# Where the large convolution matmuls stand among TensorE's small ones in a window-attention block

## The chip, the cores and the metric

The kernel runs on all 8 cores of one Trainium2 chip, the same program on each, on different parts of the image. The time is that of the slowest core, in device microseconds (us). The profile and the trace are of one execution. Engines are called TensorE (PE in the rows; its weight loads are PEld), VectorE (DVE), ScalarE (ACT), GpSimd (POOL) and SyncE (SP, whose DMA queue is SPq).

## What is computed

The input is an image of 96 channels and 512 x 512 pixels. It is normalised over its channels, attended to in windows of 8 x 8 pixels, added to itself, and followed by a small network on each pixel whose numbers are rounded to 8 bits:

```python
x = x + conv_attention(layernorm_over_channels(x))
t = to_tokens(x)
t = t + ffn_8bit(layernorm(t))            # 96 -> 384 -> 96, relu
# conv_attention, in each window of 64 pixels, 6 heads of 16 channels:
qkv = einsum('oi,bihw->bohw', qkv_w, xw) + qkv_b
qkv = depthwise_3x3(qkv) + dw_b           # padding inside the window
q, k = q * scale / norm(q), k / norm(k)
attn_ch = softmax(q @ k^T over pixels * temperature)     # 16 x 16
attn_sp = softmax(q^T @ k over channels + bias)          # 64 x 64
out = attn_ch @ v @ attn_sp
out = proj_w @ out + proj_b
```

## The kernel before

Each core has 64 units. A unit is 8 windows of 64 pixels, 512 pixels in all, and seven units are in work at once, each at another stage. One turn of the loop over SLOTS (L1143 for TensorE) is called a slot here; it takes each of seven units one stage further. `units(t)` names them by stage: `b` is read and its statistics are taken; `a` is normalised and turned from pixels to channels; `c` is convolved; `n` has its q and k normalised; `s` gets its scores and its softmax; `m` is weighed, projected and added to the input; `g` goes through the network. All is unrolled, each engine runs its own instructions in the order in which they are written, and semaphores (`after(engine, name, unit)`) tie the engines together. So the order of calls in the slot loop of an engine is the order of its work.

The products with `qkv_w` and the 3x3 filter are folded into one convolution. It writes three tiles of results: `conv_ps[0]` and `conv_ps[1]` (`conv`, 128 rows of results and up to 512 columns) and 32 rows of four window pairs in `conv_ps[2]` (`conv2`, L1000). `conv(c, j, first, last)` issues steps `first` to `last` of 12: each of steps 0 to 8 is two large matmuls (L976 and L977), each of steps 9 to 11 is one (L979). These are called the large matmuls. A step can stand anywhere between others as long as the order within a tile is kept. The other pieces that the change touches or passes are:

- `weigh_v(m)` (L1047): 96 matmuls of 64 x 32 into `wide_ps`. It waits for `vz` of VectorE. Its result `ups` lets ScalarE copy `u_sb` (L380).
- `channel_scores(s)` (L1060): 48 small matmuls into `turn_ps`; VectorE takes them up in `scale_scores` (L705), and behind that come its norms of q and k (`norm_q`, `norm_k`), which SyncE then moves by DMA (`part_heads`, L270, ahead of `move_thirds`, L276 to L280, which brings the convolution its input for the next slot).
- `spatial_scores(s)`: 3 matmuls of biases (L1033) and 48 of scores (L1022). It waits for `u_sb`. Only the last matmuls signal `sp`, and ScalarE then takes three exponentials `p_sp` (L374).
- `to_channels(... xn[0])` (L1013, the first of two in a slot): waits for GpSimd's normalised pixels `xn1` (L917).
- `weigh_channels(m)` (L1078): 48 small matmuls into the middle bank of `wide_ps`, so it waits for the exponentials of unit `s`, which read that bank.
- `turn_normalised(g, 2)` (L1013, the second) writes `conv_ps[2]`; ScalarE copies `att_sb` (L407) after `weigh_channels` and then `x2q` (L412) after this turn, in that order.
- `hidden_layer(g)` (L1098): 3 matmuls that wait for `x2q`. Behind it come `project`, `turn_qk` and the steps of tile 1, which the change leaves as they are.

Of the kernel before, what the change touches and what calls it, by code (L numbers as in the profile page):

```python
# [26 lines left out]
def metaformer_block_kernel(nc, x_chan, x_pix, conv_rows, dw_taps, matrices, rel_table, out):  # L27
# [21 lines left out]
    with ctx:  # L49
# [132 lines left out]
        def after(eng, name, unit, per=1):  # L182

            if 0 <= unit < N:
                eng.wait_ge(done[name], (unit + 1) * per)

        def after_latest(eng, *steps):

            for step in steps:
                if 0 <= step[1] < N:  # L190
                    return after(eng, *step)

        def live(unit):
            return 0 <= unit < N
# [26 lines left out]
        def by_pair(ap):  # L221
            return ap.rearrange("p (i r m) -> p i r m", r=WS, m=ROW)
# [16 lines left out]
        def units(t):  # L239
            return t + 5, t + 4, t + 3, t + 2, t + 1, t, t - 1  # L240
# [707 lines left out]
        def _(pe):  # L948
# [9 lines left out]
            def conv(c, j, first, last):  # L958

                def cols(dx):  # L960
                    return slice((dx + 1) * WIDE + j * 128, (dx + 1) * WIDE + (j + 1) * 128)

                for k in range(first, last + 1):
                    dy, dx = (STEPS[k // 3], STEPS[k % 3]) if k < 9 else (0, STEPS[k - 9])
                    r0, r1, c0, c1 = max(0, -dy), WS - max(0, dy), max(0, -dx), WS - max(0, dx)

                    def grid(ap, dr, dc):
                        return by_pair(ap)[:, :, r0 + dr:r1 + dr, (c0 + dc) * 2:(c1 + dc) * 2]

                    dst = grid(conv_ps[j][:, :], 0, 0)  # L970

                    def shifted(x):
                        return grid(x[:, c % 2, :], dy, dx)

                    if k < 9:
                        mm(dst, conv_a[:, dy + 1, cols(dx)], shifted(xa), start=(k == 0), stop=False)  # L976
                        mm(dst, conv_b[:, dy + 1, cols(dx)], shifted(xb), start=False, stop=False)  # L977
                    else:
                        step = mm(dst, conv_r[:, cols(dx)], shifted(xr), start=False, stop=(k == 11))  # L979
                if last == 11:  # L980
                    step.then_inc(done[("cva", "cvb")[j]], 1)

            def conv2(c):

                for k in range(12):
                    dy, dx = (STEPS[k // 3], STEPS[k % 3]) if k < 9 else (0, STEPS[k - 9])
                    r0, r1, c0, c1 = max(0, -dy), WS - max(0, dy), max(0, -dx), WS - max(0, dx)
                    cols = slice(3 * WIDE + (dx + 1) * PC, 3 * WIDE + (dx + 2) * PC)
                    if k < 9:
                        both = ((conv_a[:, dy + 1, cols], xa), (conv_b[:, dy + 1, cols], xb))  # L990
                    else:
                        both = ((conv_r[:, cols], xr),)
                    for w, x in both:
                        for i in range(NW // 2):

                            def grid(ap, dr, dc):
                                rows = ap.rearrange("p (r m) -> p r m", m=ROW)
                                return rows[:, r0 + dr:r1 + dr, (c0 + dc) * 2:(c1 + dc) * 2]

                            last = mm(grid(conv_ps[2][i * PC:(i + 1) * PC, 0:2 * NP], 0, 0), w,  # L1000
                                      grid(x[:, c % 2, i * 2 * NP:(i + 1) * 2 * NP], dy, dx),
                                      start=(k == 0 and x is xa), stop=(k == 11))
                last.then_inc(done["cvc"], 1)
# [7 lines left out]
            def to_channels(dst, src):  # L1011
                for j in range(NQ):
                    last = nc.tensor.transpose(dst[:, j * 128:(j + 1) * 128], src[:, j, :], ident)  # L1013
                return last
# [23 lines left out]
            def weigh_v(m):  # L1038

                after(pe, "vz", m, 2)  # L1040
                after_latest(pe, ("h16", m - 2), ("p_sp", m, PAIRS))
                for w in range(NW // 2):
                    for par in range(2):
                        for r in range(PAIRS):
                            for h in range(2):
                                px = slice(h * NP, (h + 1) * NP)
                                last = mm(wide_ps[r * PC:(r + 1) * PC, h, w * NP:(w + 1) * NP],  # L1047
                                          vz[px, w, par, r * PC:(r + 1) * PC], p_sp[px, m % 2, r, w, par, :],
                                          start=(par == 0), stop=(par == 1))
                last.then_inc(done["ups"], 1)  # L1050

            def channel_scores(s):

                after_latest(pe, ("qsq", s + 1), ("kT", s))
                for i in range(NW // 2):
                    for h in range(2):
                        p = slice(h * NP, (h + 1) * NP)
                        for r in range(PAIRS):
                            ch = slice(r * PC, (r + 1) * PC)
                            last = mm(turn_ps[ch, h, i * PC:(i + 1) * PC], qT[p, i, ch], kT[p, i, ch],  # L1060
                                      start=True, stop=True)
                last.then_inc(done["gps"], 1)

            def spatial_scores(s):

                after(pe, "u_sb", s - 1)
                biases(s)
                parted(pe, s)
                after(pe, "qn", s)
                scores(s)  # L1070
# [12 lines left out]
            def turn_normalised(g, bank):  # L1083

                if not live(g + 5):
                    after(pe, "xn2", g, NQ)
                after(pe, "v2", g + 4)
                if bank == 1:
                    after(pe, "ksq", g + 3)
                to_channels(conv_ps[bank][0:C, :], xn[1]).then_inc(done["x2ps"], 1)  # L1090
# [23 lines left out]
            def turn_attended(m):  # L1114

                after(pe, "x1", m)
                to_pixels(conv_ps[2], x1[:, m % 2, :]).then_inc(done["xT2"], 1)
# [25 lines left out]
            for t in SLOTS:  # L1143
                b, a, c, n, s, m, g = units(t)
                if live(c):
                    if c == 0:
                        pe.wait_ge(s_edge, 1)
                        pe.wait_ge(s_upper, 16 * UPPER_MOVES)
                        pe.wait_ge(s_w, 16 * MOVES)
                        pe.wait_ge(s_bias, 16 * BIAS_MOVES)  # L1150
                        after(pe, "xh_lo", c)
                    pe.wait_ge(s_thirds[c % 2], 16 * THIRDS * (c // 2 + 1))
                    after(pe, "xs2", g)
                    conv2(c)
                    after(pe, "qsq", n)
                    conv(c, 0, 0, 0)
                if live(m):
                    weigh_v(m)
                if live(s):
                    channel_scores(s)  # L1160
                if live(c):
                    conv(c, 0, 1, 2)
                if live(s):
                    spatial_scores(s)
                if live(c):
                    conv(c, 0, 3, 6)
                if live(a):
                    after(pe, "xn1", a, NQ)
                    after(pe, "ksq", n)
                    to_channels(conv_ps[1][0:C, :], xn[0]).then_inc(done["xps1"], 1)  # L1170
                if live(m):
                    weigh_channels(m)
                if live(g):
                    turn_normalised(g, 2)
                if live(c):
                    conv(c, 0, 7, 11)
                if live(g):
                    hidden_layer(g)
                if live(m):
                    project(m)  # L1180
                if live(n):
                    turn_qk(n)
                if live(a):
                    after(pe, "xh_lo", a)
                if live(c):
                    conv(c, 1, 0, 4)
                if live(m):
                    turn_attended(m)
                if live(c):
                    conv(c, 1, 5, 7)  # L1190
                if live(g):
                    output_layer(g, wide_ps[:, 2, :])
                if live(s):
                    turn_v(s)
                if live(c):
                    conv(c, 1, 8, 11)
# [93 lines left out]
```

## Time and profile before

| | us |
|---|---|
| median of 3 runs | 1419.71 (1418.4 to 1420.21) |
| the profiled execution | 1417.1 |
| its span, slowest core (core 0) | 1415.2 |
| its fastest core (core 4) | 1399.8 |

| engine | busy, share of the span |
|---|---|
| TensorE, matmuls | 88% |
| TensorE, weight loads | 56% |
| VectorE | 62% |
| ScalarE | 56% |
| GpSimd | 24% |

Busy time is an average over a span. A matmul's time reaches from its start to a modelled end that overlaps the next one's start, so the pace of TensorE is read from the distance of starts. Idle time is given with what ended it; "issue" means that the profile shows nothing that TensorE waited for.

### The profile page before, as it was taken

What the parts mean: (1) busy time and instruction counts of PE and PEld (TensorE: products, weight loads), DVE (VectorE), ACT (ScalarE), POOL (GpSimd) and SP (SyncE); (2) the same over time, 40 slices, a digit from 0 to 9 for tenths busy, and PEclk for the clock granted to TensorE, in tenths of its full rate; (3) what the DMA queues carried; (4) which work ended last, traced back from release to release, by engine and by line L of the source; (5) the groups of instructions that cost most, each with busy time, mean ns of one, the idle gap of its engine ahead of it and who ended that gap; (6) DMA issues with size and microseconds to landing.
All of it is one profiled execution on the core that took longest, in us unless ns stands there. A gap on an engine that the chain in (4) does not pass through costs nothing.

```text
span 1415.2 us, 64504 instructions; the slowest of 8 cores (1399.8 to 1415.2 us)
## 1 busy us (share of the span) xinstructions
PE 1241.0 (88%) x25990; PEld 790.6 (56%) x25990; DVE 882.4 (62%) x3024; ACT 786.8 (56%) x1487; POOL 337.6 (24%) x586
## 2 busy tenths in 40 slices
PE   0289999899999999999989999999999999999974
PEld 0156566566655656565656565666555565666542
DVE  1445667576667666766666666666666766666652
ACT  0144566566655655566556565655565565566544
POOL 1111212231223123222221222122213212222111
PEclk9999999999999999999999999999999999999975
DMA  1311122122211222121212212121212122111100
GB/s 56 78 41 44 50 54 48 45 53 51 51 46 51 52 48 51 48 56 45 50 48 52 48 46 54 45 52 48 54 45 48 49 47 51 48 49 41 38 25 17
DMA packets 108728, 68.05 MB, mean 48 GB/s; under 512 B 81105, under 2 KB 95665, under 8 KB 108337
## 3 DMA queue, kind: packets, MB, share of 16 engines
q1 hardware_dynamic: 108194, 63.37, 18.2%
q8 instruction: 208, 3.41, 1.0%
q14 instruction: 86, 0.70, 0.2%
q10 hardware_dynamic: 240, 0.57, 0.1%
HBM read 27.25 MB, written 12.58 MB: 28 GB/s over the span
## 4 chain that ended last, share of the span: by engine, by line
PE 84%; issue 7%; DMA 3%; ACT 2%; DVE 1%; SPq 1%; POOL 1%; POOLq 0%; DVEq 0%; ACTq 0%
PE conv_ps L976 16%; PE conv_ps L977 14%; PE wide_ps L1022 5%; PE conv_ps L979 5%; PE wide_ps L1047 5%; PE conv_ps L1000 5%; PE wide_ps L1078 5%; PE conv_ps L1013 5%; PE conv_ps L1106 4%; PE wide_ps L1033 3%; DMA dw_all<-dw_taps 3%; PE wide_ps L1098 3%; PE turn_ps L1007 3%; PE wide_ps L1123 3%; PE turn_ps L1138 3%
## 5 line engine op out<-in xcount | busy, mean ns | idle before, releaser
L976 PE MATMUL conv_ps<-xa,conv_a 128*128 128x448 f16 (+2 forms) x1152 | 403.4, 350 | 1.0 <-DVE xb L841 1.0
L977 PE MATMUL conv_ps<-xb,conv_b 128*128 128x448 f16 (+2 forms) x1152 | 401.6, 349 | 2.1 <-issue 2.1
L925 POOL TENSOR_TENSOR o_sb<-x,fb 96x512 f32<-96x512 f32 x64 | 74.2, 1160 | 789.1 <-DVE fb L806 789.1
L374 ACT ACTIVATE p_sp<-wide_ps 128x512 f32<-128x512 f32 x192 | 100.8, 598 | 230.3 <-PE wide_ps L1022 230.3
L917 POOL TENSOR_SCALAR xn<-xp,ln_r,ln_nb 128x96 f32<-128x96 f32 x256 | 156.0, 622 | 92.6 <-DVE ln_nb L584 92.6
L976 PEld LDWEIGHTS conv_ps<-xa,conv_a 128*128 128x128 f16 x1152 | 115.9, 101 | 86.2 <-issue 17.5
L757 DVE SCALAR_TENSOR_TENSOR x<-conv_ps,mats,xc 96x512 f32<-96x512 f32 x64 | 47.8, 747 | 175.5 <-PE conv_ps L1106 175.5
L917 POOL TENSOR_SCALAR xn<-x_pix,ln_r,ln_nb 128x96 f32<-128x96 f32 x256 | 104.2, 422 | 192.1 <-DVE ln_nb L584 192.1
L977 PEld LDWEIGHTS conv_ps<-xb,conv_b 128*128 128x128 f16 x1152 | 113.4, 98 | 63.9 <-issue 2.5
L418 ACT ACTIVATE h<-wide_ps 128x1536 f16<-128x1536 f32 x64 | 92.8, 1450 | 80.5 <-PE wide_ps L1098 80.5
L1013 PE MATMUL conv_ps<-mats,xn 128*96 128x128 f32 x512 | 82.0, 284 | 48.6 <-POOL xn L917 47.8
L590 DVE TENSOR_REDUCE qk_ss<-qk_sq 96x8 f32<-96x512 f32 x128 | 86.8, 678 | 59.7 <-ACT qk_sq L362 59.7
L770 DVE TENSOR_REDUCE z_sp<-p_sp 128x24 f32<-128x1536 f32 x64 | 111.4, 1741 | 0.0
L432 ACT ACTIVATE hq<-hb 128x1536 fp8e5<-128x1536 f16 x64 | 95.0, 1484 | 27.9 <-DVE hb L764 27.9
L1047 PE MATMUL wide_ps<-p_sp,vz 64*32 64x64 f32 x6144 | 82.8, 224 | 23.9 <-issue 19.4
L1047 PEld LDWEIGHTS wide_ps<-p_sp,vz 64*32 64x32 f32 x6144 | 69.6, 108 | 53.8 <-issue 53.7
L979 PE MATMUL conv_ps<-xr,conv_r 102*128 102x448 f16 (+1 forms) x384 | 97.9, 363 | 0.0
L1022 PE MATMUL wide_ps<-kx,qn 32*64 32x128 f32 x3072 | 84.8, 286 | 12.5 <-issue 12.1
L1013 PEld LDWEIGHTS conv_ps<-mats,xn 128*96 128x96 f32 x512 | 54.9, 129 | 70.6 <-issue 59.0
L1022 PEld LDWEIGHTS wide_ps<-kx,qn 32*64 32x64 f32 x3072 | 63.4, 138 | 48.4 <-issue 48.4
L362 ACT ACTIVATE qk_sq<-conv_ps,unscale 96x512 f32<-96x512 f32 x128 | 86.3, 674 | 0.0
L1060 PE MATMUL turn_ps<-kT,qT 64*32 64x32 f32 x3072 | 44.4, 201 | 41.1 <-issue 41.1
(118 smaller groups left out, 2350.6 us busy)
## 6 DMA issues: line engine op xcount, KB each, us to landing
xp<-x_pix SPq DMA_DIRECT2D x64, 192.0 KB, 3.5
kx<-kn SPq DMA_DIRECT2D x384, 32.0 KB, 2.1
xc<-x_chan SPq DMA_DIRECT2D x64, 192.0 KB, 2.6
out<-o_sb SPq DMA_DIRECT2D x64, 192.0 KB, 2.5
xr<-xa SPq DMA_DIRECT2D x128, 28.0 KB, 1.9
xa<-xa SPq DMA_DIRECT2D x64, 32.0 KB, 1.8
xb<-xa SPq DMA_DIRECT2D x64, 32.0 KB, 1.8
xr<-xa SPq DMA_DIRECT2D x64, 32.0 KB, 1.9
```

The lines of the kernel that those rows point to most:

```text
L374: nc.scalar.activation(p_sp[:, s % 2, r, :, :, :].rearrange("p w a n -> p (w a n)"), wide_ps[:, r, :], ACT.Exp).then_inc(done["p_sp"], 1)
L418: nc.scalar.activation(h16[:, :, :], wide_ps[:, :, :], ACT.Copy).then_inc(done["h16"], 1)
L432: nc.scalar.activation(hq[:, :, :], hb16[:, :, :], ACT.Copy, saturate=False)\
L590: nc.vector.tensor_reduce(qk_ss[:, half, :].rearrange("p (i h) -> p i h", h=2), unpaired(qk_sq[:, half, :]), AX.X, ALU.add).then_inc(done[ ...
L770: nc.vector.tensor_reduce(z_sp[:, :, :, :].rearrange("p r w a -> p (r w a)"), p_sp[:, s % 2, :, :, :, :].rearrange("p r w a n -> p (r w a) ...
L917: nc.gpsimd.tensor_scalar(xn[i - 1][:, j, :], src(j), ln_r[:, i - 1, j:j + 1], ln_nb[:, i - 1, j:j + 1], ALU.mult, ALU.add).then_inc(done[ ...
L976: mm(dst, conv_a[:, dy + 1, cols(dx)], shifted(xa), start=(k == 0), stop=False)
L977: mm(dst, conv_b[:, dy + 1, cols(dx)], shifted(xb), start=False, stop=False)
L979: step = mm(dst, conv_r[:, cols(dx)], shifted(xr), start=False, stop=(k == 11))
L1013: last = nc.tensor.transpose(dst[:, j * 128:(j + 1) * 128], src[:, j, :], ident)
L1022: last = mm(wide_ps[half:half + NP, r, col:col + 2 * NP], qn[ch, s % 2, w * NP:(w + 1) * NP], kx[ch, s % 2, w, :, :].rearrange("p a n -> p ...
L1047: last = mm(wide_ps[r * PC:(r + 1) * PC, h, w * NP:(w + 1) * NP], vz[px, w, par, r * PC:(r + 1) * PC], p_sp[px, m % 2, r, w, par, :], star ...
```

## The change

In TensorE's loop, the twelve steps of tile 0 are spread in another way. Nothing else is changed: VectorE, ScalarE, GpSimd and SyncE have the same instructions in the same order, and TensorE has the same ones in another order.

```diff
                     conv2(c)
                     after(pe, "qsq", n)
-                    conv(c, 0, 0, 0)
+                    conv(c, 0, 0, 4)
                 if live(m):
                     weigh_v(m)
+                if live(c):
+                    conv(c, 0, 5, 6)
                 if live(s):
                     channel_scores(s)
                 if live(c):
-                    conv(c, 0, 1, 2)
+                    conv(c, 0, 7, 8)
                 if live(s):
                     spatial_scores(s)
-                if live(c):
-                    conv(c, 0, 3, 6)
                 if live(a):
                     after(pe, "xn1", a, NQ)
                     after(pe, "ksq", n)
                     to_channels(conv_ps[1][0:C, :], xn[0]).then_inc(done["xps1"], 1)
+                if live(c):
+                    conv(c, 0, 9, 11)
                 if live(m):
                     weigh_channels(m)
                 if live(g):
                     turn_normalised(g, 2)
-                if live(c):
-                    conv(c, 0, 7, 11)
                 if live(g):
                     hidden_layer(g)
```

The first place is TensorE from the end of `conv2` to the scores, before. L1047 is `weigh_v`, L1060 the channel scores, L1033 and L1022 the spatial scores; a row with x47 or x23 is the rest of the same piece, and for these four lines the trace has two matmuls to a count.

```order
L976 MATMUL conv_ps<-xa,conv_a 128x512 [waits s_qsq]
L977 MATMUL conv_ps<-xb,conv_b 128x512
L1047 MATMUL wide_ps<-p_sp,vz 32x64 [waits s_vz,s_h16]
L1047 MATMUL wide_ps<-p_sp,vz 32x64 x47
L1060 MATMUL turn_ps<-kT,qT 32x32 [waits s_qsq]
L1060 MATMUL turn_ps<-kT,qT 32x32 x23
L976 MATMUL conv_ps<-xa,conv_a 128x32x14
L977 MATMUL conv_ps<-xb,conv_b 128x32x14
L976 MATMUL conv_ps<-xa,conv_a 128x32x14
L977 MATMUL conv_ps<-xb,conv_b 128x32x14
L1033 MATMUL wide_ps<-rel_both,fold 128x512 [waits s_u_sb]
```

The same place after the change, from the end of step 4:

```order
L976 MATMUL conv_ps<-xa,conv_a 128x4x7x14
L977 MATMUL conv_ps<-xb,conv_b 128x4x7x14
L1047 MATMUL wide_ps<-p_sp,vz 32x64 [waits s_vz,s_h16]
L1047 MATMUL wide_ps<-p_sp,vz 32x64 x47
L976 MATMUL conv_ps<-xa,conv_a 128x4x7x14
L977 MATMUL conv_ps<-xb,conv_b 128x4x7x14
L976 MATMUL conv_ps<-xa,conv_a 128x4x112
L977 MATMUL conv_ps<-xb,conv_b 128x4x112
L1060 MATMUL turn_ps<-kT,qT 32x32 [waits s_qsq]
L1060 MATMUL turn_ps<-kT,qT 32x32 x23
L976 MATMUL conv_ps<-xa,conv_a 128x4x7x14
L977 MATMUL conv_ps<-xb,conv_b 128x4x7x14
```

Ten large matmuls stand ahead of `weigh_v` instead of two, four between it and the channel scores instead of none, and four behind those as before. The second place is TensorE from the last scores to `hidden_layer`, before:

```order
L976 MATMUL conv_ps<-xa,conv_a 128x4x112
L977 MATMUL conv_ps<-xb,conv_b 128x4x112
L1013 MATMUL conv_ps<-mats,xn 96x128 [waits s_xn1,s_ksq]
L1013 MATMUL conv_ps<-mats,xn 96x128 x3
L1078 MATMUL wide_ps<-u_sb,aT_ch 32x64 [waits s_p_sp]
L1078 MATMUL wide_ps<-u_sb,aT_ch 32x64 x23
L1013 MATMUL conv_ps<-mats,xn 96x128 [waits s_v2]
L1013 MATMUL conv_ps<-mats,xn 96x128 x3
L976 MATMUL conv_ps<-xa,conv_a 128x4x7x14
L977 MATMUL conv_ps<-xb,conv_b 128x4x7x14
L976 MATMUL conv_ps<-xa,conv_a 128x4x7x14
L977 MATMUL conv_ps<-xb,conv_b 128x4x7x14
```

Behind these rows stand the three large matmuls of L979 and then `hidden_layer`; ahead of them, behind the scores, stand six more large ones. After the change:

```order
L1022 MATMUL wide_ps<-kx,qn 64x128 x23
L1013 MATMUL conv_ps<-mats,xn 96x128 [waits s_xn1,s_ksq]
L1013 MATMUL conv_ps<-mats,xn 96x128 x3
L979 MATMUL conv_ps<-xr,conv_r 128x512
L979 MATMUL conv_ps<-xr,conv_r 128x32x14 x2
L1078 MATMUL wide_ps<-u_sb,aT_ch 32x64 [waits s_p_sp]
L1078 MATMUL wide_ps<-u_sb,aT_ch 32x64 x23
L1013 MATMUL conv_ps<-mats,xn 96x128 [waits s_v2]
L1013 MATMUL conv_ps<-mats,xn 96x128 x3
L1098 MATMUL wide_ps<-x2q,w1T 128x512 [waits s_x2q]
L1098 MATMUL wide_ps<-x2q,w1T 128x512 x2
```

Between the scores and `weigh_channels` the three matmuls of L979 are left of eight large ones, and between the second L1013 and `hidden_layer` none is left of seven.

## Rows read from the trace of the kernel before

**Rows 1.** The page: TensorE's busy time, share and count; the instruction queue's packets and MB.

```profile
PE 1241.0 (88%) x25990; PEld 790.6 (56%) x25990; DVE 882.4 (62%) x3024; ACT 786.8 (56%) x1487; POOL 337.6 (24%) x586
...
q8 instruction: 208, 3.41, 1.0%
```

**Rows 2.** Waits of TensorE: line, releaser, us in total, times, longest.

```profile
PE turn_ps L1060 <- issue: 41.1, 24, 2.5
...
PE wide_ps L1078 <- ACT p_sp L374: 2.8, 4, 1.3
```

**Rows 3.** Timeline of TensorE, one slot: start, length, line, operation, count, [idle before].

```profile
672.75 0.24 PE L1000 MATMUL conv_ps<-xa,conv_a 128*32 128x128 f16 x4
...
673.88 0.39 PE L976 MATMUL conv_ps<-xa,conv_a 128*128 128x512 f16 x1
...
674.41 1.08 PE L1047 MATMUL wide_ps<-p_sp,vz 64*32 64x64 f32 x84
676.84 0.33 PE L1047 MATMUL wide_ps<-p_sp,vz 64*32 64x64 f32 x12 [1.34 <-issue]
...
677.57 0.36 PE L976 MATMUL conv_ps<-xa,conv_a 128*128 128x448 f16 x1
...
678.34 0.81 PE L1033 MATMUL wide_ps<-rel_both,fold 128*128 128x512 f16 x3
679.08 1.12 PE L1022 MATMUL wide_ps<-kx,qn 32*64 32x128 f32 x48
680.13 0.36 PE L976 MATMUL conv_ps<-xa,conv_a 128*128 128x448 f16 x1
...
681.56 0.60 PE L1013 MATMUL conv_ps<-mats,xn 128*96 128x128 f32 x4
682.09 1.09 PE L1078 MATMUL wide_ps<-u_sb,aT_ch 32*32 32x64 f32 x48
683.11 0.64 PE L1013 MATMUL conv_ps<-mats,xn 128*96 128x128 f32 x4
683.59 0.33 PE L976 MATMUL conv_ps<-xa,conv_a 128*128 128x392 f16 x1
...
684.25 0.76 PE L979 MATMUL conv_ps<-xr,conv_r 102*128 102x512 f16 x3
684.85 0.81 PE L1098 MATMUL wide_ps<-x2q,w1T 96*128 96x512 fp8e5 x3
...
692.83 0.24 PE L1000 MATMUL conv_ps<-xa,conv_a 128*32 128x128 f16 x4
```

**Rows 4.** TensorE's timeline: the first matmuls of two slots 58 slots apart, and `weigh_v`.

```profile
147.21 0.24 PE L1000 MATMUL conv_ps<-xa,conv_a 128*32 128x128 f16 x4
...
1326.50 0.24 PE L1000 MATMUL conv_ps<-xa,conv_a 128*32 128x128 f16 x4
...
1328.16 1.20 PE L1047 MATMUL wide_ps<-p_sp,vz 64*32 64x64 f32 x96
1329.15 0.62 PE L1060 MATMUL turn_ps<-kT,qT 64*32 64x32 f32 x48
1329.70 0.36 PE L976 MATMUL conv_ps<-xa,conv_a 128*128 128x448 f16 x1
```

**Rows 5.** Timeline of ScalarE in the slot of rows 3.

```profile
680.31 1.58 ACT L374 ACTIVATE p_sp<-wide_ps 128x512 f32<-128x512 f32 x3 [2.40 <-PE wide_ps L1022]
...
683.85 0.59 ACT L412 ACTIVATE x2q<-conv_ps 96x512 fp8e5<-96x512 f32 x1
```

**Rows 6.** TensorE's timeline at one of the four waits for the exponentials.

```profile
1216.07 1.09 PE L1078 MATMUL wide_ps<-u_sb,aT_ch 32*32 32x64 f32 x48 [0.15 <-ACT p_sp L374]
```

**Rows 7.** Timeline of GpSimd in the slot that begins at 692.83.

```profile
698.15 2.84 POOL L917 TENSOR_SCALAR xn<-xp,ln_r,ln_nb 128x96 f32<-128x96 f32 x4
```

**Rows 8.** Timeline of SyncE's queue in the slot of rows 3: the last moved thirds.

```profile
687.32 1.92 SPq L280 DMA_DIRECT2D xr<-xa  x3
```

**Rows 9.** Busy time by window: PE, PEld, DVE, ACT, POOL (counts), granted clock, DMA.

```profile
714.70:718.10 3.40, 1.40 (x116) 1.10 (x102) 2.64 (x12) 0.91 (x3) 1.86 (x5) 1.00 0.44 121
718.10:721.50 3.40, 3.26 (x30) 1.49 (x35) 2.27 (x11) 0.00 (x0) 2.59 (x4) 0.51 0.08 17
```

## The prediction

> **What bounds the kernel now.** I read the page first. TensorE's matmuls fill 88% of the span, no other engine is over 62% [rows 1]. So a slot is as long as TensorE's own work plus its holes, and the question is which holes the new order closes and which it opens. The list of waits shows what the holes are [rows 2]: the largest one inside the loop is put down to "issue" and stands before the channel scores, 24 times, up to 2.5 us. A wait for data is rare: `weigh_channels` waited for the exponentials 4 times of 64, 2.8 us in all. The timeline of one slot then gives the pace of every piece by the distance of starts [rows 3]:
>
> conv2 1.13 (672.75 to 673.88); step 0 of tile 0 0.53 (to 674.41); weigh_v and the channel scores 1.54 without a hole (1328.16 to 1329.70, of it 0.99 for `weigh_v` [rows 4]); steps 1 and 2 0.77 (677.57 to 678.34); biases 0.74; scores 1.05 (to 680.13); steps 3 to 6 1.43 (to 681.56); first turn 0.53; `weigh_channels` 1.02 (to 683.11); second turn 0.48; steps 7 and 8 0.66; steps 9 to 11 0.60 (to 684.85); and the rest, which the change leaves alone, 7.98 (to 692.83). The sum is 18.46 us.
>
> The mean slot takes (1326.50 - 147.21) / 58 = 20.33 us [rows 4]. So 1.87 us per slot are holes and low clock. The slot shown takes 20.08 us and has one hole, inside `weigh_v` (1.34 us between modelled ends, 1.62 us by this sum) [rows 3].
>
> **What the "issue" holes are.** I take them for waits for TensorE's own instructions. The instruction queue moved 208 packets for 2 x 25990 matmuls and loads, 250 for each packet, or 125 pairs of load and matmul [rows 1]. Call that a page. The hole lies 12 pairs before the end of `weigh_v` [rows 3]. One page earlier are 84 pairs of `weigh_v`, the two of step 0 and about 40 of the 84 pairs of conv2, so the page began near 673.88 - 40/84 x 1.13 = 673.34. From there to the end of the hole are 3.50 us. If the next page is ordered when the last one is entered, a page needs about 3.5 us however short its work is, and the small matmuls use one up in 2.1 us (0.54 + 0.53 + 84/96 of 0.99). A large matmul takes 0.17 to 0.22 us and uses up one pair; one of `weigh_v` takes 0.01. That is what the new order can win: large ones between the small ones stretch a page.
>
> The Trainium skill has a rule that speaks against any such gain, in "Runtime: NRT & Kernel Launch", section "Instruction fetch mechanics": the stream comes in blocks of 256 instructions, and crossing from one to the next costs one bump of a DMA's tail, "mostly hidden". The trace agrees on the size of a block and not on what it costs, if the 1.34 us of the hole are such a crossing. By that rule the holes have another cause and the reordering would not close them; that is the fourth rival below.
>
> **What the change removes.** Pages first. In the new order the work between two page starts, for 125 pairs, is: from the first of `weigh_v`, 0.99 + 0.71 (steps 5 and 6) + 25/48 x 0.55 = 2.0 us, a wait of 1.5; from its middle, 0.50 + 0.71 + 0.55 + 0.66 + 0.74 + 0.4 of scores = 3.6, no wait; from step 3, 0.71 + 0.99 + 0.71 + 0.2 = 2.6, a wait of 0.9; from step 0, 3.9, none; from the middle of conv2, 0.54 + 2.01 + 0.8 = 3.35, 0.15. Only a page start in some 52 of every 125 pairs meets a real wait, 0.8 us in the mean, which is 0.33 per slot; with the small ones 0.4. Bounds: none, and 0.8 if a page needs 4 us. Low clock next: at 714.7 to 718.1 TensorE was busy for 1.40 of 3.40 us and in the next 3.4 us the granted clock was 0.51, the lower of the two levels [rows 9]. It takes at most half of 3.4 us. The holes of the new order are shorter than the 2.5 us of rows 2, so I count no such stretch as my value; one in ten slots, up to 10 us in all, is inside the range.
>
> **What the change adds.** Two waits that were covered.
>
> (1) `weigh_channels` waits for the three exponentials. They start 0.18 us after the scores give way (680.31 against 680.13) and take 1.58 us [rows 3, 5]; where TensorE did wait for them it began 0.15 us after their end [rows 6]. So 1.91 us from the last score to `weigh_channels`. Before, steps 3 to 6 and the first turn lay in that time, 1.43 + 0.53 = 1.96 us: covered by a hair. Now it is the first turn and steps 9 to 11, 0.53 + 0.60 = 1.13. **A wait of 0.78 us in each slot.**
>
> (2) `hidden_layer` waits for `x2q`, which ScalarE makes after `att_sb`, which follows `weigh_channels`. `x2q` ended at 683.85 + 0.59 = 684.44, 1.33 us after the start of the second turn [rows 3, 5]; with 0.15 for the signal 1.48. Before, the turn and steps 7 to 11 covered it (0.48 + 0.66 + 0.60 = 1.74). Now only the turn does. **A wait of 1.00 us in each slot.** Neither can fall below nothing, and both hang on ScalarE's own lengths, which the change does not touch. Their upper end is about 0.3 us more each, if ScalarE is late with the work before.
>
> The two add up, since the second starts from the end of the first piece. Nothing behind `hidden_layer` gains from them: those pieces depend on its time alone.
>
> What costs nothing. `weigh_v` and the spatial scores come later, so `vz`, `u_sb` and the moved k are all the more ready: between `weigh_v` and the biases, which wait for `u_sb`, there are now 0.71 + 0.55 + 0.66 = 1.92 us, against 0.55 + 0.77 = 1.32 before. The first turn comes at 1.13 + 2.01 + 0.99 + 0.71 + 0.55 + 0.66 + 0.74 + 1.05 = 7.84 us after the slot's start. GpSimd's pixels were ready at 700.99 - 692.83 = 8.16 us [rows 7], so the turn may wait up to 0.4 us, but then `weigh_channels` would stand at 8.3 + 1.13 = 9.4, and the exponentials hold it to 7.84 + 1.91 = 9.75 anyway: no cost on top. The channel scores end later, and with them VectorE's norms and SyncE's moves behind them: at 1.13 + 2.01 + 0.99 + 0.71 + 0.55 = 5.4 us of the slot, where the slot shown had them end at 4.8 because of its hole (677.57 - 672.75). In that slot the last moved thirds were issued by 689.24 and conv2 began at 692.83 [rows 3, 8], which leaves 3.6 us. A further 0.6 us is taken from these, and up to 1.5 more where a page wait comes first. Then 1.5 us are left, or 2.0 with the longer slot, and I count it as covered; if it were not, each us of lateness would be a us of that slot.
>
> **The sum.** 18.46 + 0.78 + 1.00 + 0.40 = 20.64 us per slot, against 20.33: +0.31 us. Over some 60 full slots that is +19 us. The profiled execution took 1417.1 us, which makes 1436; its median stood 2.6 us higher. I predict **1438 us**, 1.3% slower.
>
> **The rivals.**
>
> *The page waits go altogether.* If a page needs 2.5 us or less when other traffic is out of its way, the 0.4 us vanish and the slot is 20.24: 60 x -0.09 = -5, so 1414 us. For it: the conv steps spread the orders of pages. Against it: the 3.5 us read from rows 3 would have to fall by a third. This is the one mechanism by which the kernel is not slower, and it decides at 0.09 us of page wait per slot. Chance 0.13.
>
> *The waits are half of what I worked out* (ScalarE begins earlier on what it has): 0.9 instead of 1.78, the slot 19.8, -34 us, 1386. Nothing in rows 5 speaks for it. Chance 0.05.
>
> *The clock falls more often.* From 7.84 to 12.2 us of each slot TensorE would idle 1.78 us of 4.4 and do small matmuls for 1.0 of the rest. The stretch that preceded the low clock in rows 9 was busy for 41%. If the new one is taken for such in one slot of four, 15 slots lose up to 1.7 us each, +25: 1462; in half of them, 1488. Against it: two holes of under a us each, not one of two. Chance 0.16.
>
> *The "issue" holes have another cause and stay.* Then the slot is 20.33 + 1.78, +107: 1526 us. Against it: the count of one page in rows 3. Chance 0.03.
>
> *SyncE's moves come too late for conv2.* The thirds are the last thing due; it would show as conv2 waiting for a DMA, and decides when the 3.6 us above are used up. Chance 0.01, at 1460.
>
> My forecast, from 1424 to 1454, has the remaining 0.62.
>
> **How the numbers follow.** The likeliest is 1438. The range leaves out the 0.05 below and a little over half of the clock's case and the two last above: 1410 to 1466. About 0.2% is what a measurement can tell from no change. Faster by more than that: most of the 0.13 and the 0.05, 0.17. Within it, 0.04. Slower, 0.79.
>
> **What would show it.** In the profile after, the waits of TensorE should name `L1078 <- p_sp` and `L1098 <- x2q` in nearly all of 60 slots, with some 0.6 and 0.8 us each between modelled ends (the modelled end hides 0.1 to 0.2). The "issue" holes should fall to a quarter and lie inside or just behind `weigh_v`. The distance from the last score to `weigh_channels` should be 1.9 us and from the second turn to `hidden_layer` 1.5. The rest should keep its 7.98 us. If those distances hold and the time is still lower, my value for the pages is wrong; if PE's clock shows more low slices than before, the clock's case is the one.

## The result and the profile after

The changed kernel takes 1455.02 us, the median of 4 runs (1451.9 to 1457.94), against 1419.96 before; the ratio is 1.0244 with a 95% interval of 1.0216 to 1.0272. The profiled execution took 1455.7, its span is 1453.8 on the slowest core and 1431.8 on the fastest. It is slower, as forecast, and by 35 us where 18 were forecast. In some executions of every kernel the cores of half the chip ran at a lower clock and took longer; the other times and ratios here leave these executions out.

The page of the kernel after: first the engines, then the granted clock, the lines that now wait, and GpSimd's pixels.

```profile
PE 1260.8 (87%) x25990; PEld 784.0 (54%) x25990; DVE 872.9 (60%) x3024; ACT 788.7 (54%) x1487; POOL 291.6 (20%) x586
...
PEclk9999998999999999999999999899999999999976
...
L917 POOL TENSOR_SCALAR xn<-xp,ln_r,ln_nb 128x96 f32<-128x96 f32 x256 | 110.0, 445 | 92.1 <-DVE ln_nb L584 92.1
...
L1078 PE MATMUL wide_ps<-u_sb,aT_ch 32*32 32x64 f32 x3072 | 70.1, 215 | 43.3 <-ACT p_sp L374 43.3
L1098 PE MATMUL wide_ps<-x2q,w1T 96*128 96x512 fp8e5 x192 | 59.3, 422 | 51.2 <-ACT x2q L412 51.2
```

The waits of TensorE after (line, releaser, total, times, longest) answer to [rows 2]:

```profile
PE wide_ps L1098 <- ACT x2q L412: 51.2, 61, 1.0
...
PE wide_ps L1078 <- ACT p_sp L374: 43.3, 63, 1.3
...
PE turn_ps L1060 <- issue: 4.3, 8, 2.2
```

So the trade is plain. Before the channel scores the waits for "issue" fell from 41.1 us in 24 to 4.3 us in 8. Two waits for ScalarE now come in nearly every slot, 94.5 us together. Before, the one of `weigh_channels` came 4 times [rows 2], and the one of `hidden_layer` once:

```profile
PE wide_ps L1098 <- ACT x2q L412: 0.8, 1, 0.8
```

The timeline of TensorE for one slot without any other hole, core 6 after, answers to [rows 3]:

```profile
736.61 0.39 PE L976 MATMUL conv_ps<-xa,conv_a 128*128 128x512 f16 x1
...
738.61 1.19 PE L1047 MATMUL wide_ps<-p_sp,vz 64*32 64x64 f32 x96
739.74 0.34 PE L976 MATMUL conv_ps<-xa,conv_a 128*128 128x392 f16 x1
...
740.55 0.62 PE L1060 MATMUL turn_ps<-kT,qT 64*32 64x32 f32 x48
...
742.52 1.12 PE L1022 MATMUL wide_ps<-kx,qn 32*64 32x128 f32 x48
743.57 0.64 PE L1013 MATMUL conv_ps<-mats,xn 128*96 128x128 f32 x4
744.04 0.76 PE L979 MATMUL conv_ps<-xr,conv_r 102*128 102x512 f16 x3
745.47 1.09 PE L1078 MATMUL wide_ps<-u_sb,aT_ch 32*32 32x64 f32 x48 [0.66 <-ACT p_sp L374]
746.49 0.64 PE L1013 MATMUL conv_ps<-mats,xn 128*96 128x128 f32 x4
747.96 0.81 PE L1098 MATMUL wide_ps<-x2q,w1T 96*128 96x512 fp8e5 x3 [0.83 <-ACT x2q L412]
```

And ScalarE in that slot, which answers to [rows 5]:

```profile
743.75 1.57 ACT L374 ACTIVATE p_sp<-wide_ps 128x512 f32<-128x512 f32 x3 [3.26 <-PE wide_ps L1022]
...
747.23 0.59 ACT L412 ACTIVATE x2q<-conv_ps 96x512 fp8e5<-96x512 f32 x1
```

From the last score to `weigh_channels` are 745.47 - 743.57 = 1.90 us (1.91 was forecast), from the second turn to `hidden_layer` 747.96 - 746.49 = 1.47 (1.48). The slot began at 735.48 and the next one at 755.94: 20.46 us, of which 7.98 lie behind the start of `hidden_layer`, as before.

All eight cores together give this table, worked out from the distance between the first matmuls of conv2 in 58 slots of each core. "Shortest" is the shortest slot, "plain" the mean without the slots that were longer by over 1.2 us than the usual one. The last column counts the slots in which the record of the granted clock has the lower of its two levels, 0.50 of full speed (1.2 GHz, against 2.4 GHz at 1.00).

| | shortest | plain | mean of all | slots with low clock, by core |
|---|---|---|---|---|
| before | 19.69 | 20.03 to 20.14 | 20.22 to 20.46 | 7, 6, 8, 6, 3, 5, 5, 8 |
| after | 20.45 | 20.51 to 20.59 | 20.60 to 21.05 | 4, 2, 8, 1, 4, 5, 10, 3 |

On the undisturbed part of the slots the change costs some 0.5 us. Low clock adds 0.03 us per slot on core 3 and 0.47 on core 6, the slowest one. It is not more frequent than before: 37 slots of 464 have it, and 48 did before; it costs 0.21 us per slot in the mean of the cores, and 0.25 before. What changed is its place and its spread. Before it began 5 to 8 us after the start of the slot, in 45 of the 48 slots behind an "issue" hole of 1.8 to 3.0 us, and lasted 3.4 us in all but one; now it begins at 12 to 14 us, behind the second of the new waits, and in 16 of the 37 slots it lasts 6.8 us. On core 6 it came in three slots running. The windows of core 6 after (PE, PEld, DVE, ACT, POOL with counts, granted clock, DMA):

```profile
216.80:220.20 3.40, 2.05 (x55) 1.34 (x52) 2.62 (x13) 2.83 (x6) 0.00 (x0) 1.00 0.18 33
220.20:223.60 3.40, 3.25 (x7) 1.38 (x8) 0.00 (x0) 1.46 (x2) 0.00 (x0) 0.50 0.20 40
223.60:227.00 3.40, 3.40 (x15) 1.92 (x14) 3.25 (x6) 2.47 (x3) 0.00 (x0) 0.50 0.33 81
```

and the first matmuls of three slots that follow each other, by TensorE's timeline:

```profile
207.87 0.24 PE L1000 MATMUL conv_ps<-xa,conv_a 128*32 128x128 f16 x4
...
231.61 0.24 PE L1000 MATMUL conv_ps<-xa,conv_a 128*32 128x128 f16 x4
...
255.45 0.24 PE L1000 MATMUL conv_ps<-xa,conv_a 128*32 128x128 f16 x4
```

The two slots are 23.74 and 23.84 us long, 3.2 more than a plain one. The stretch ahead of the low clock has the first of the new waits and most of the second in it, and TensorE busy for 60%.

### The profile page after: what moved, and what is told of

The parts are those of the page before. It is cut to its first block, busy times and chain, and to the rows that moved or that the text cites. A ratio compares the mean times of both kernels' runs of the same rounds, so it can differ in the third digit from the quotient of the medians.

```text
span 1453.8 us, 64504 instructions; the slowest of 8 cores (1431.8 to 1453.8 us)
## 1 busy us (share of the span) xinstructions
PE 1260.8 (87%) x25990; PEld 784.0 (54%) x25990; DVE 872.9 (60%) x3024; ACT 788.7 (54%) x1487; POOL 291.6 (20%) x586
## 4 chain that ended last, share of the span: by engine, by line
PE 79%; ACT 10%; issue 4%; DMA 3%; SPq 2%; DVE 1%; ACTq 0%; POOLq 0%; DVEq 0%
PE conv_ps L976 16%; PE conv_ps L977 14%; PE conv_ps L1000 5%; PE wide_ps L1078 5%; PE wide_ps L1047 5%; PE wide_ps L1022 5%; PE conv_ps L1106 4%; ACT p_sp L374 4%; PE wide_ps L1098 4%; PE turn_ps L1007 3%; DMA dw_all<-dw_taps 3%; PE wide_ps L1033 3%; PE wide_ps L1123 3%; PE turn_ps L1138 3%; PE conv_ps L979 3%
## 5 line engine op out<-in xcount | busy, mean ns | idle before, releaser
L757 DVE SCALAR_TENSOR_TENSOR x<-conv_ps,mats,xc 96x512 f32<-96x512 f32 x64 | 47.8, 747 | 171.3 <-PE conv_ps L1106 171.3
L917 POOL TENSOR_SCALAR xn<-x_pix,ln_r,ln_nb 128x96 f32<-128x96 f32 x256 | 104.3, 422 | 188.4 <-DVE ln_nb L584 188.4
L917 POOL TENSOR_SCALAR xn<-xp,ln_r,ln_nb 128x96 f32<-128x96 f32 x256 | 110.0, 445 | 92.1 <-DVE ln_nb L584 92.1
L1013 PE MATMUL conv_ps<-mats,xn 128*96 128x128 f32 x512 | 83.1, 285 | 44.2 <-POOL xn L917 44.2
L705 DVE SCALAR_TENSOR_TENSOR g_ch<-turn_ps,mats 96x256 f32<-96x256 f32 x64 | 30.7, 480 | 149.8 <-PE turn_ps L1060 149.8
L1078 PE MATMUL wide_ps<-u_sb,aT_ch 32*32 32x64 f32 x3072 | 70.1, 215 | 43.3 <-ACT p_sp L374 43.3
L1098 PE MATMUL wide_ps<-x2q,w1T 96*128 96x512 fp8e5 x192 | 59.3, 422 | 51.2 <-ACT x2q L412 51.2
L1078 PEld LDWEIGHTS wide_ps<-u_sb,aT_ch 32*32 32x32 f32 x3072 | 61.5, 105 | 69.2 <-issue 69.1
L979 PE MATMUL conv_ps<-xr,conv_r 102*128 102x448 f16 (+1 forms) x384 | 97.4, 362 | 0.0
L1013 PEld LDWEIGHTS conv_ps<-mats,xn 128*96 128x96 f32 x512 | 50.9, 127 | 62.5 <-issue 56.8
L1047 PE MATMUL wide_ps<-p_sp,vz 64*32 64x64 f32 x6144 | 79.1, 222 | 4.7 <-ACT h L418 4.4
```

The lines of the kernel that those rows point to most:

```text
L917: nc.gpsimd.tensor_scalar(xn[i - 1][:, j, :], src(j), ln_r[:, i - 1, j:j + 1], ln_nb[:, i - 1, j:j + 1], ALU.mult, ALU.add).then_inc(done[ ...
L1078: last = mm(wide_ps[ch, 1, w * NP:(w + 1) * NP], aT_ch[ch, m % 2, w % 2 * (NW // 2) + w // 2, :], u_sb[ch, w * NP:(w + 1) * NP], start=Tru ...
L1098: last = mm(wide_ps[:, j, :], w1T[:, j * 128:(j + 1) * 128], x2q[:, :], start=True, stop=True)
```

## Experiments

The theory: the change costs two waits that were covered by large matmuls, one for the exponentials and one for `x2q`, and wins waits for TensorE's own instructions, which come in blocks. The main rival: large matmuls in the dense part cost by themselves, and the waits only show where that time ends up. A second one: the "issue" holes have nothing to do with the instruction stream.

### Is the wait for x2q a cost? Steps 7 to 11 back ahead of hidden_layer

```diff
                 if live(s):
                     channel_scores(s)
-                if live(c):
-                    conv(c, 0, 7, 8)
                 if live(s):
                     spatial_scores(s)
...
-                if live(c):
-                    conv(c, 0, 9, 11)
                 if live(m):
                     weigh_channels(m)
                 if live(g):
                     turn_normalised(g, 2)
+                if live(c):
+                    conv(c, 0, 7, 11)
```

> The order of after, but steps 7 to 11 of tile 0 stand ahead of hidden_layer again (0 to 4, weigh_v, 5 and 6, channel scores, scores, first turn, weigh_channels, second turn, 7 to 11, hidden_layer). Theory of the two uncovered waits: the wait for x2q goes (cover 0.48 + 1.26 = 1.74 us against the 1.48 needed), and the wait for the exponentials grows from 0.78 to 1.91 - 0.53 = 1.38 us, so the slot without page waits goes from 20.45 to about 20.05 us and the kernel to some 1430 us, between before and after. Rival, that large matmuls in the dense part cost by themselves (switching between kinds of matmuls, more low clock) and the waits are only where that time shows: no change from after, 1450 or more, the other wait growing by as much as this one shrinks.

Measured: 1427.07 us, ratio to before 1.0070 (1.0025 to 1.0114). The waits of TensorE and its timeline in this kernel:

```profile
PE wide_ps L1078 <- ACT p_sp L374: 77.7, 63, 1.7
...
PE wide_ps L1098 <- ACT x2q L412: 0.8, 1, 0.8
```

```profile
663.26 0.64 PE L1013 MATMUL conv_ps<-mats,xn 128*96 128x128 f32 x4
665.16 1.09 PE L1078 MATMUL wide_ps<-u_sb,aT_ch 32*32 32x64 f32 x48 [1.26 <-ACT p_sp L374]
```

The wait for `x2q` is down to one, at start-up. The shortest slot is 20.05 us, the number expected. From the last score to `weigh_channels` it is again 1.90 us: with less under it, the wait is longer, and the distance stays. The rival needed a time like after's. Of the 28 us won against after, 0.40 us per slot (20.45 to 20.05) make 24; low clock is also rarer, 20 slots on the eight cores where after has 37.

### Is the wait for the exponentials a cost? Steps 5 to 8 back behind the scores

```diff
                 if live(m):
                     weigh_v(m)
-                if live(c):
-                    conv(c, 0, 5, 6)
                 if live(s):
                     channel_scores(s)
-                if live(c):
-                    conv(c, 0, 7, 8)
                 if live(s):
                     spatial_scores(s)
+                if live(c):
+                    conv(c, 0, 5, 8)
```

> Steps 0 to 4 ahead of weigh_v as in after, but 5 to 8 back between the scores and the first turn, 9 to 11 ahead of weigh_channels, nothing ahead of hidden_layer. Theory of the two uncovered waits: the wait for the exponentials goes (cover 1.37 + 0.53 + 0.60 = 2.50 us against 1.91) and the wait for x2q stays at 1.00 us; with no large matmuls between weigh_v, the channel scores and the scores the page waits come back in part, 0.3 to 0.6 us per slot. Slot 18.5 + 1.0 + 0.5 = 20.0 us, kernel about 1428 us. Rival (the waits are only a symptom): no change from after.

Measured: 1424.58 us, ratio 1.0040 (1.0018 to 1.0063). Its waits:

```profile
PE wide_ps L1098 <- ACT x2q L412: 51.2, 61, 1.0
...
PE wide_ps L1033 <- ACT u_sb L380: 17.7, 44, 0.4
PE turn_ps L1060 <- issue: 14.1, 16, 2.5
...
PE wide_ps L1022 <- issue: 10.2, 20, 0.9
...
PE wide_ps L1078 <- ACT p_sp L374: 2.1, 2, 1.3
```

The wait for the exponentials went, the one for `x2q` kept its 51.2 us, and the "issue" holes came back in part, since nothing large stands between `weigh_v` and the scores. A third wait that I had not in mind appeared: `u_sb`, up to 0.4 us, as only the channel scores lie between `weigh_v` and the biases. The shortest slot is 19.92, the plain mean 20.41 to 20.52. There is hardly any low clock: 3 slots on all eight cores together.

### Take the wait away and leave the order: one exponential instead of three

`weigh_channels` writes only the middle bank of `wide_ps`. ScalarE takes that bank first, and TensorE waits for it alone.

```diff
-                for r in range(PAIRS):
+                for r in (1, 0, 2):
                     spatial_exp(s, r)
...
-                after_latest(pe, ("p_sp", m + 1, PAIRS), ("u_sb", m))
+                if live(m + 1):
+                    pe.wait_ge(done["p_sp"], (m + 1) * PAIRS + 1)
+                else:
+                    after(pe, "u_sb", m)
```

> after, but ScalarE takes the exponential of the middle bank first and weigh_channels waits for that one alone, since it writes only that bank. Same work on every engine. Theory of the two waits in its simplest form: the wait for the exponentials (0.78 us) goes and the one for x2q stays at 1.00, -47 us, 1408. In the form with ScalarE's queue: ScalarE still has to do the other two exponentials, e_ch and xa before att_sb and x2q, which sets x2q at 3.75 us after the last score; hidden_layer can start 3.9 us after it instead of 4.4, so 0.5 us per slot, -32 us, about 1423. Then the wait before weigh_channels is gone and the one before hidden_layer has grown from 1.0 to about 1.25 us. Rival (symptom): 1455.

Measured: 1391.4 us in the profiled execution and 1390.1 in a second one; there are only these two, so there is no interval. Before took 1417.61 us beside them. All eight cores of the profiled execution lie between 1382.7 and 1389.5 us. TensorE's timeline, core 0:

```profile
653.11 0.64 PE L1013 MATMUL conv_ps<-mats,xn 128*96 128x128 f32 x4
653.59 0.76 PE L979 MATMUL conv_ps<-xr,conv_r 102*128 102x512 f16 x3
654.28 1.09 PE L1081 MATMUL wide_ps<-u_sb,aT_ch 32*32 32x64 f32 x48
655.30 0.64 PE L1013 MATMUL conv_ps<-mats,xn 128*96 128x128 f32 x4
656.80 0.59 PE L1101 MATMUL wide_ps<-x2q,w1T 96*128 96x512 fp8e5 x2 [0.86 <-ACT x2q L412]
```

ScalarE in the same slot has no idle time left between the exponentials and `x2q`:

```profile
654.78 0.42 ACT L402 ACTIVATE e_ch<-gs_ch 96x256 f32<-96x256 f32 x1
655.09 0.59 ACT L464 ACTIVATE xa<-conv_ps 96x512 f16<-96x512 f32 x1
655.57 0.60 ACT L407 ACTIVATE att_sb<-wide_ps 96x512 f32<-96x512 f32 x1
656.04 0.61 ACT L412 ACTIVATE x2q<-conv_ps 96x512 fp8e5<-96x512 f32 x1
```

No wait is left before `weigh_channels`. `hidden_layer` begins 3.69 us after the last score instead of 747.96 - 743.57 = 4.39, since ScalarE's queue holds `x2q` back: 0.70 us won per slot, where I had expected 0.5 with the queue and 0.78 without. The shortest slot is 19.75 against 20.45. That is some 42 us. The time fell by 64, to 32 us below the 1423 expected. The rest is mostly the clock, which the expectation had left as it was: none of the 464 slots has a low clock, after had 1 to 10 per core, which cost its slowest core 27 us. So of two waits within 4.4 us, the first removed, the low clock went too.

### The same edit made to before

> before, with the middle bank's exponential first and weigh_channels waiting for it alone: the edit that took 27 to 30 us from before's time when it was made to after. Theory: it takes away a wait, and before has that wait covered (1.96 us of work against 1.91; 2.8 us of waiting in all), so the time is that of before within 0.3%. Rival, that the edit is worth something in itself (ScalarE's order, the bank released sooner for others): some 20 us or more faster here as well.

Measured: 1412.81 us, ratio 0.9987 (0.9968 to 1.0006). No difference that a measurement can tell. The edit is worth nothing where the wait is covered.

### Are the "issue" holes waits for instructions?

```diff
                                         ident[0:rows_j, 0:rows_j]).then_inc(s_turned, 1)
+            for _ in range(60):
+                nc.tensor.transpose(wide_ps[0:KA, 0, 0:TILE_M[2]], w_scaled[0:TILE_M[2], 2, :],
+                                    ident[0:TILE_M[2], 0:TILE_M[2]])
```

> before, with 60 more small transposes on TensorE ahead of the loop, while it waits for its first data; they write a bank that is not yet in use. Theory of pages (the issue holes are waits for TensorE's own instruction stream, which comes in blocks of 256): each hole of the loop lies 60 pairs of load and matmul earlier than the one of the same slot before; the hole that stood 12 pairs before the end of weigh_v in the slot of rows 3 should stand some 72 pairs before its end or go to another border of a block 125 pairs on. Holes are found at one fixed remainder of the count of TensorE's instructions modulo 256, and that remainder does not move though the work under it does. Time within 0.3% of before. Rival, that the holes come from the work itself (a busy memory, a semaphore, two kinds of matmuls meeting): they stay at the same matmul of the same piece.

Measured: 1418.38 us, ratio 0.9994 (0.9964 to 1.0025). From the records of TensorE on core 0, counted from the first of the program and from the first of each slot, for the holes of over 0.6 us in eight slots (number 32 is the slot of [rows 3], whose hole stands 24 instructions before the end of `weigh_v`):

```
slot                                  31   32   33   34   35   36   37   38
before: instruction in the slot      409  343  533  467  401  335  525  459
shifted: instruction in the slot     545  479  413  347  537  471  405  339
difference                          +136 +136 -120 -120 +136 +136 -120 -120
number in the program, modulo 256    187, in all sixteen
```

The 60 pairs are 120 instructions, and +136 is -120 + 256, the next border of a block. In 57 slots all 52 such holes of before in these pieces and all 54 of the shifted kernel stand at 187 modulo 256. The work under them is another, their remainder is the same. So it is the instruction stream that sets where a hole stands, and not a semaphore or a meeting of two kinds of matmuls.

### Order alone, with both covers in view

```diff
                     after(pe, "qsq", n)
-                    conv(c, 0, 0, 4)
+                    conv(c, 0, 0, 3)
                 if live(m):
                     weigh_v(m)
                 if live(c):
-                    conv(c, 0, 5, 6)
+                    conv(c, 0, 4, 5)
                 if live(s):
                     channel_scores(s)
-                if live(c):
-                    conv(c, 0, 7, 8)
...
                 if live(c):
-                    conv(c, 0, 9, 11)
+                    conv(c, 0, 6, 7)
                 if live(m):
                     weigh_channels(m)
                 if live(g):
                     turn_normalised(g, 2)
+                if live(c):
+                    conv(c, 0, 8, 11)
```

> Order alone, as in after, but spread with both covers in view: steps 0 to 3 ahead of weigh_v, 4 and 5 behind it, none behind the channel scores, 6 and 7 behind the first turn, 8 to 11 ahead of hidden_layer. Cover for the exponentials 0.53 + 0.71 = 1.24 us against 1.91, so a wait of 0.67; cover for x2q 0.48 + 0.93 = 1.41 against 1.48, so 0.07. Work 18.69 us (with the 0.22 us that the switches between kinds of matmuls cost in after). Theory of covers and blocks of instructions: slot 19.45 without and 19.7 with waits for instructions, 0.3 of low clock at most; kernel about 1384 us, below both. Rival, that any large matmul ahead of weigh_v costs more than it wins: above 1420.

Measured: 1388.69 us, ratio to before 0.9844 (0.9808 to 0.9880). The shortest slot is 19.41 (19.45 was expected), the plain mean 19.72 to 19.92. Its waits on core 1:

```profile
PE wide_ps L1078 <- ACT p_sp L374: 29.3, 60, 1.3
...
PE wide_ps L1022 <- issue: 4.7, 11, 0.8
PE turn_ps L1060 <- issue: 4.2, 8, 2.5
```

The idea of the change was sound, and its dose was not. Large matmuls among the small ones win, as long as most of those that cover ScalarE stay; the wait that is left for the exponentials is 0.49 us per slot.

### Order and one exponential, and with three more orders

The first of these is the kernel above with the edit of the one exponential. The second adds this on the other engines, moved and not changed: on SyncE `move_thirds` ahead of `part_heads`, on ScalarE `channel_exp` behind `eight_bits`, on VectorE the lower half of the pixels (L841) ahead of `channel_sums`.

> The order of the run above and the middle bank's exponential first, weigh_channels waiting for it alone. Theory: both data waits go. The first exponential is ready 0.93 us after the last score (cover 1.24), x2q at 3.54 us and usable at 3.69 us after it, against 0.53 + 0.71 + 1.02 + 0.48 + 0.93 = 3.67 us of work. Slot 18.76 us plus 0.3 for instructions, kernel about 1345 us. Rival within it: SyncE moves the thirds of the next slot only after k's parts, and they land at about 18.2 us of the slot; with any lateness conv2 waits for a DMA, then 1350 to 1375 and waits of L1000 for xr in many slots.

> The run above, and three changes of order on other engines: SyncE moves the thirds before k's parts, ScalarE takes the channel exponential after x2q, VectorE makes the lower half of the normalised pixels before the channel sums. Takes the rival of the run above away: if thirds were late there, this is faster by what L1000 waited; x2q is ready about 0.4 us sooner, so hidden_layer never waits. Slot 18.75 plus 0.3, about 1343 us. If nothing was late in the run above: the same time within 0.3%.

Measured: 1362.52 us, ratio 0.9646 (0.9626 to 0.9665), and 1355.97 us, ratio 0.9589 (0.9573 to 0.9605). Both beat before and after, and miss their expectations, by 18 and 13 us. TensorE's waits in the second, core 1:

```profile
PE turn_ps L1060 <- issue: 11.5, 13, 2.2
...
PE wide_ps L1022 <- issue: 6.3, 14, 0.8
```

The shortest slot is 18.93 where the sum had 18.75, and 0.18 us in 60 slots are 11 of the 13 us missed; the plain mean is 19.27 to 19.40. Waits for data are gone but for those of the first slots, and the waits for instructions are 0.4 us per slot on this core and not 0.3. The rival, thirds that land late, did not come: conv2 waited for a DMA three times in the first kernel, 10.8 us in all with the 8.5 of the very first slot. What the second kernel wins beyond the first, 6.5 us, is more than the 2.4 us less of that waiting. What the rest is stays open, as does which of the three moves brings it.

## Why the prediction was right, and where it missed

**The two waits, right in size and place.** 0.78 and 1.00 us were worked out, and the distances of 1.91 and 1.48 us behind them read 1.90 and 1.47 after. The runs show that each is a cost. Where the wait for `x2q` went, 1427.07 us were left of 1455, although the other wait grew by 0.6 us as expected; where the wait for the exponentials went, 1424.58, although "issue" holes and a wait for `u_sb` came in its place. The clearest is the run with one exponential, in which TensorE's order stayed that of after; the same edit made to before is worth nothing.

**The rest of the slot, right.** 7.98 us stayed. No wait for `u_sb` or `vz` came up in after, and those for the moved thirds (11.3 us, 11.2 before) and for the pixels (44.2 us, 47.8 before) did not grow. For the pixels the reason was another than mine: in that slot they were ready 742.46 - 735.48 = 6.98 us after its start and not at 8.16 as in [rows 7]. The four operations took 1.65 us instead of 2.84:

```profile
740.81 1.65 POOL L917 TENSOR_SCALAR xn<-xp,ln_r,ln_nb 128x96 f32<-128x96 f32 x4
```

VectorE waits longer for the channel scores then (149.8 us in all, 68.9 before) and works at another time. What L917 ran beside differs with that: before, VectorE's products of L615 (q and k times their norms) ran at the same time as L917 for 429 us on the eight cores together, and after for 2 us. No run isolates this.

**The sum of the work, a term missing.** I took 18.46 us of work for both orders. `weigh_v` takes 0.99 us when the channel scores follow [rows 4], and 739.74 - 738.61 = 1.13 when large matmuls do; between the first of those four and the channel scores are 0.81 us where 0.71 were counted. That is 0.24 us more per slot, 14 us over 60. A smaller slip changes nothing: 0.54 + 0.53 + 84/96 of 0.99 is 1.94 us and not 2.1; the trace has 2.00.

**The waits for instructions, mis-sized.** I left 0.40 us per slot. In 56 slots of each core, after has 51 holes of over 0.5 us on its eight cores, 5.6 us per core or 0.10 per slot, and before had 467, 86 us per core. The step that failed is "a page needs about 3.5 us however short its work is". In the slot of [rows 3] it held. The block that ran dry was entered at 673.26 us, the packet of the instruction queue with the next one ran from 674.12 to 675.33, the work was used up at 675.26, and TensorE went on at 676.84. At the holes of before the packet began 1.1 us (median) after the block in work was entered, and TensorE went on 1.4 us after the packet's end (1.25 to 1.56 in nine holes of ten). In after, 90 blocks with under 3 us of work, the usual one with 2.2, passed with no hole, because their packet began earlier: 0.3 us (median) ahead of the entry. In the slot of after shown above it ran from 737.89, the block was entered at 738.69 and used up at 740.86, and no hole followed. So 3.5 us is no constant: what counts is when the packet begins. A long block ahead is not what decides it, since before had a hole behind each of the 144 short blocks that followed one of 4.5 to 10 us (short is under 3 us of work). Why the packet begins earlier in the new order stays open. By the Trainium skill, "Runtime: NRT & Kernel Launch", section "Instruction fetch mechanics", the cost of crossing a border of 16 KiB is mostly hidden. Of the shape (256 instructions) the trace shows the same; of the cost, before shows 58 visible crossings per core and after 6.

**What the holes cost before, hidden in the mean.** I compared with the mean slot before, 20.33 us. Its holes of 86 us per core were not all on the path: in the slots with a small hole the first turn stood at 8.42 us, waiting for GpSimd's pixels, and the slot came to 19.69 all the same. The 8 slots of before with no hole over 0.3 us and no low clock waited for the pixels and took 19.72 us in the mean. Without any hole before would have stood at 19.7 and not at 18.5. The sum for the new order does not use this.

**The clock, the term that missed most.** "I count no such stretch as my value" was wrong. Without the clock the forecast of the slot was good, by luck: the two terms above nearly cancel (+0.24 and -0.30), so the plain slot of core 6 after, 20.57, is close to the 20.64 of the sum. For the profiled execution 1436 us were worked out and 1455.7 measured. On core 6, the slowest, 10 slots with a low clock cost 0.47 us per slot, 27 us; the shorter plain slot takes back 4 of them and the first and last slots 3. Core 3 lost 2 us to the clock and ended at 1436.9. The low clock is not a new cost, though. It was in the 20.33 us of before, and I let it go together with the long holes; in fact it came in 37 slots of 464 instead of 48, behind the new waits and not behind the holes, and more of it on one core. That is the third rival in its mechanism, two waits close together, in fewer slots than I gave it (1 in 13, and 1 in 6 on core 6, where I took 1 in 4) and at a higher price (2.8 us on core 6 where I took 1.7), since the clock stayed low for twice as long as in [rows 9] in 6 of its 10 slots. The run with one exponential shows it: with the first of the two waits gone, no slot has a low clock.

**The rivals.** That the page waits go altogether was nearly so (0.10 us per slot were left), and yet the kernel is slower: the 1414 us that I gave it leave out the 0.24 us of work and the clock. That the holes stay fell with the profile, 51 of 467 being left, and their cause with the shifted stream. That the two waits are half fell with the distances. That SyncE's moves come too late did not show either, by the 11.3 us above.

## What to carry to other kernels

Before large instructions are moved into a dense stretch, list what they cover where they stand now: here 1.96 us lay over a wait of 1.91 and 1.74 over one of 1.48, so next to nothing could be taken from the first and 0.26 us from the second. A wait that names no releaser and returns at the same remainder of an engine's instruction count was here one for its instruction stream. Spreading the small instructions took most of these holes away, 467 to 51. A smaller wait can be had instead of more cover: one exponential of three was all that the next step needed. With it the order of after, which costs 2.4% alone, took 1.9% less than before, and the order with both covers in view, which wins 1.6% alone, won 3.5%.

## What the runs showed of the hardware

- TensorE's instructions come in blocks of 256, by packets of 16 KiB that take 0.9 to 1.4 us. A hole of 0.5 to 2.9 us stands at a border when the packet comes late; TensorE goes on some 1.4 us after its end. Sixty pairs of instructions ahead of the loop moved every hole by 120 instructions and left the time as it was (ratio 0.9994).
- Going over between the large 16-bit matmuls and the small 32-bit ones took time that only the distance of starts shows: 0.14 us more from `weigh_v` to large ones than from `weigh_v` to the channel scores, and 0.10 us more from the large ones to the channel scores than counted.
- The lower clock followed a stretch with TensorE busy for 60% in after and for 41% in [rows 9]. Before it stood behind a hole of 1.8 to 3.0 us in 45 of 48 slots, and after behind two shorter waits, so it is not only one long hole that leads to it. When it came, it could come again in the next slots at the same place: at core 6, slots of 23.74 and 23.84 us one after the other.
- The same four operations of GpSimd took 2.84 us in [rows 7] and 1.65 after. Before, VectorE's L615 ran beside L917 for 429 us on eight cores and after for 2 us; that this is the cause was seen and not tested.
